# Six transformer sublayers on one core: order of the projection's jobs, grouping of stack loads, width of the relative tables' matmuls, operands of the routing logits, place of the halves

**Profile.** One profiled execution on the slowest core, in us unless ns is written; L12 is line 12 of the kernel. 1 busy time (PEld: TensorE's weight loads), 2 busy tenths in 40 slices (PEclk: granted clock), 3 DMA queues, 4 the chain that ended last, 5 costly groups with the idle time before them and its releaser, 6 DMA issues. The chain is left out here.

```text
span 1990.0 us, 39157 instructions
## 1 busy us (share of the span) xinstructions
PE 1583.8 (80%) x13340; PEld 1256.0 (63%) x13340; DVE 1238.6 (62%) x2421; ACT 799.4 (40%) x1613; POOL 790.9 (40%) x962
## 2 busy tenths in 40 slices
PE   4958867889998588854594799639987999999990
PEld 2536645857765255534353366438877999999990
DVE  4657756266646766744126888455664777777776
ACT  2311112634543143431122266422115777777770
POOL 1332113240002600130431510037885878787870
PEclk8979978589998688875797799759998999999995
DMA  2558915354304733239313632104116666666645
GB/s 92 175 181 213 197 27 158 127 137 117 107 1 135 173 79 74 45 105 301 95 49 95 183 100 78 41 2 146 65 65 223 230 221 221 228 217 233 211 150 211
DMA packets 286766, 274.03 MB, mean 138 GB/s; under 512 B 59034, under 2 KB 263677, under 8 KB 280959
## 3 DMA queue, kind: packets, MB, share of 16 engines
q1 hardware_dynamic: 214839, 222.00, 36.0%
q10 hardware_dynamic: 63072, 28.66, 5.8%
q0 software_dynamic: 8688, 21.16, 2.9%
HBM read 194.74 MB, written 79.35 MB: 138 GB/s over the span
## 5 line engine op out<-in xcount | busy, mean ns | idle before, releaser
L831 DVE TENSOR_REDUCE a_maxima<-psum 128x2 f32<-128x512 f32 x384 | 256.9, 686 | 129.2 <-PE psum L611 69.6
L89 PE MATMUL psum<-e_x_split,e_up_split 128*128 128x256 f32 x2340 | 311.9, 283 | 7.5 <-DVE e_x_split L1824 7.5
L796 ACT ACTIVATE a_probs<-psum 128x512 f32<-128x512 f32 x384 | 224.8, 598 | 230.4 <-PE psum L633 138.6
L89 PEld LDWEIGHTS psum<-e_x_split,e_up_split 128*128 128x128 f32 x2340 | 292.9, 189 | 7.9 <-DVE e_x_split L1824 7.9
L1868 POOL TENSOR_TENSOR e_up_split<-e_up_raw,e_up_split 128x512 fp32r<-128x512 f32 x195 | 252.8, 1297 | 90.0 <-ACT e_up_split L1790 88.2
L1760 PE MATMUL psum<-e_down_split,e_hidden_split 128*128 128x256 f32 x1170 | 173.5, 284 | 0.4 <-DVE e_hidden_split L1850 0.4
L1760 PEld LDWEIGHTS psum<-e_down_split,e_hidden_split 128*128 128x128 f32 x1170 | 152.4, 188 | 0.6 <-DVE e_hidden_split L1850 0.6
L1845 DVE TENSOR_TENSOR psum<-psum,e_silu 128x256 f32<-128x256 f32 x195 | 83.7, 429 | 106.8 <-ACT e_silu L1811 106.7
L1829 DVE TENSOR_TENSOR e_down_split<-e_down_raw,e_down_split 128x256 fp32r<-128x256 f32 x195 | 146.6, 752 | 0.0
L611 PE MATMUL psum<-s_k_stack,s_q_stack 96*128 96x256 bf16 x512 | 120.6, 291 | 29.3 <-DVEq L814 22.5
L1790 ACT ACTIVATE e_up_split<-e_up_raw 128x512 fp32r<-128x512 f32 x195 | 121.4, 624 | 20.7 <-DMA e_up_raw<-in_w_ffn 20.7
(11 more groups left out here) (245 smaller groups left out, 3243.5 us busy)
## 6 DMA issues: line engine op xcount, KB each, us to landing
e_up_raw<-in_w_ffn SPq DMA_DIRECT2D x39, 1280.0 KB, 7.4
e_down_raw<-in_w_ffn SPq DMA_DIRECT2D x39, 640.0 KB, 4.2
s_q_stack<-scr_q SPq DMA_DIRECT2D x192, 128.0 KB, 3.2
s_k_stack<-scr_k SPq DMA_DIRECT2D x140, 128.0 KB, 3.1
scr_q<-p_parts SPq DMA_DIRECT2D x40, 384.0 KB, 2.7
scr_k<-p_parts SPq DMA_DIRECT2D x40, 384.0 KB, 3.1
scr_x<-empty_row ACTq DMA_DIRECT2D x1, 10140.0 KB, 47.1
e_x_pack<-scr_x SPq DMA_DIRECT2D x39, 260.0 KB, 4.8
```

The costliest lines, as they stand in the source:

```text
L89: last = eng.matmul(out, lhs(a, k), rhs(b, k), start=i == 0, stop=i == len(terms) - 1)
L796: act.activation(PB[:, u % PR], st_bank(u), ACT.Exp, scale=0.25).then_inc(S["probs"], 1)
L831: dve.tensor_reduce(MX[:, u // 8, :, u % 8], s_bank(u), AX.X, ALU.max).then_inc(S["s_used"], 1)
```

**Old kernel.**

| what | value |
|---|---|
| time, median of 3 | 1988.12 us (1985.87 to 1990.55) |
| time of the profiled execution | 1991.96 us |
| its span | 1990.0 us |
| PE, DVE, ACT, POOL busy | 80%, 62%, 40%, 40% of the span |
| granted TensorE clock, mean | 0.865 |

**Reference program.**

```python
x = x + conv0(_gn(x))      # L0: linear attention along the columns, plus the same along the rows; 16 heads of 16
x = x + conv1(_gn(x))      # L1: softmax attention over an image, with relative position terms
t = _to_tokens(x)
t = t + attn2(_ln_t(t))    # L2: softmax attention with its own output norm
t = t + ffn2(_ln_t(t))     # 8 experts, the best one of each token
t = t + attn3(_ln_t(t))    # L3: softmax attention
t = t + ffn3(_ln_t(t))     # a shared expert, and the best 4 of 8
...
def _self_attention(x, w_qkv, w_out, heads):
    qkv = x @ w_qkv
    ...
    dots = jnp.einsum('bhie,bhje->bhij', q, k) * d ** (-0.5)
    out = jnp.einsum('bhij,bhje->bhie', dots, v)
    ...
# L1, the relative terms:
rel_h = jnp.einsum('bhwc,hkc->bhwk', rq, Rh)
rel_w = jnp.einsum('bhwc,wkc->bhwk', rq, Rw)
attn = attn + rel_h[:, :, :, :, None] + rel_w[:, :, :, None, :]
...
# L2, the routing:
logits = jnp.einsum('btd,ed->bte', x, Wg)
selected = jnp.argmax(logits, axis=-1)
...
# L3, the routing:
gate = jnp.einsum('bsd,ed->bse', x, Wg) + routing_bias
_, top_idx = jax.lax.top_k(gate, K)
...
probs = jax.nn.softmax(masked_gate, axis=-1)
```

**Change tried.**

- The first projection does the rows (not turned) first and the columns second, and the linear attention takes them in the same order.
- SyncE issues the stack loads of the linear attention after all four spills of a step, no longer two behind each spill.
- `relative` works on units of 2048 tokens: 64 matmuls of 128 columns where there were 128 of 64. ScalarE empties each PSUM bank once, into f32, and makes the first bf16 part from there by halves of 1024 tokens. The stack loads of image 0 come behind the spills of the last unit's first half.
- The routing logits are made with the weights (8 columns) as the loaded operand and 256 tokens moving, copied to SBUF, and turned by transposes of 128 tokens.
- In the norm ahead of the L2 experts the raw tokens are transposed and multiplied; mean and deviation are taken out of the logits afterwards.
- In the norm ahead of the L3 experts both halves of tokens and weights are made (ScalarE and VectorE) that `route` had made (ScalarE and GpSimd), and the routing bias is loaded there.

```diff
@@ -106,7 +106,7 @@
     link(dve.tensor_tensor(r, r, t, ALU.mult))
 
...
@@ -129,10 +129,18 @@
                                                      ph.sem("var_ready"), ph.sem("std_ready"))
         chain, normed = ph.sem("chain"), ph.sem("normed")
         w_loaded, w_hi, w_lo = ph.sem("w_loaded"), ph.sem("w_hi"), ph.sem("w_lo")
-        WG = ph.sbuf("wg", [P, KD, ROUTED]) if wg is not None else None
         if wg is not None:
-            wg_loaded, logits_done = ph.sem("wg_loaded"), ph.sem("logits_done")
-        src = X if gn else U
+            WG = ph.sbuf("wg", [P, KD, ROUTED])
+            LT = ph.sbuf("logits_t", [ROUTED, TOKENS])
+            wg_loaded, logits_done, lt_ready, logits_turned, halved = (
+                ph.sem(s) for s in ("wg_loaded", "logits_done", "lt_ready", "logits_turned", "halved"))
+            lt_bank = lambda b: ps[0:ROUTED, 5 + b % 2, 0:SEQ]
+        if raw:
+            ONES = ph.sbuf("ones", [P, P])
+            CM = ph.sbuf("centre", [P, TILES, ROUTED])
+            SW = ph.sbuf("wg_sum", [P, ROUTED])
+            ones_there, summed = ph.sem("ones_there"), ph.sem("summed")
+        src = X if gn or raw else U
         mean = (lambda t: ME[:, 0, t:t + 1]) if gn else (lambda t: MV[:, t, 0:1])
 
         def pair(b):
...
             def _(pe):
                 def logits(b):
                     pe.wait_ge(evacuated, b + 1)
+                    if b >= 2:
+                        pe.wait_ge(lt_ready, b - 1)
+                    matmuls(pe, lt_bank(b), lambda k: WG[:, k, :], lambda k: RT[:, k, b * SEQ:(b + 1) * SEQ],
+                            KD).then_inc(logits_done, 1)
+
+                def turn_logits(b):
+                    pe.wait_ge(lt_ready, b + 1)
                     for t in (2 * b, 2 * b + 1):
-                        last = matmuls(pe, ps[:, 4, t * ROUTED:(t + 1) * ROUTED], lambda k: RT[:, k, t * P:(t + 1) * P],
-                                       lambda k: WG[:, k, :], KD)
-                    last.then_inc(logits_done, 1)
-
-                if wg is not None:
-                    pe.wait_ge(wg_loaded, 16)
+                        last = pe.transpose(ps[:, 4, t * ROUTED:(t + 1) * ROUTED], LT[:, t * P:(t + 1) * P],
+                                            ident[0:ROUTED, 0:ROUTED])
+                    last.then_inc(logits_turned, 1)
+
                 for b in range(IMAGES):
-                    if wg is not None and b >= 2:
-                        logits(b - 2)
-                    if not gn:
+                    if not (gn or raw):
                         pe.wait_ge(normed, 2 * b + 2)
                     if b >= 4:
...
@@ -180,9 +188,20 @@
                             last = pe.transpose(pair(b)[:, k, j * P:(j + 1) * P],
                                                 src[:, 2 * b + j, k * P:(k + 1) * P], ident[:])
                     last.then_inc(transposed, 1)
+                    if wg is not None:
+                        if b == 1:
+                            pe.wait_ge(wg_loaded, 16)
+                        if b >= 1:
+                            logits(b - 1)
+                        if b >= 2:
+                            turn_logits(b - 2)
                 if wg is not None:
-                    logits(IMAGES - 2)
                     logits(IMAGES - 1)
+                    turn_logits(IMAGES - 2)
+                    turn_logits(IMAGES - 1)
+                if raw:
+                    pe.wait_ge(ones_there, 1)
+                    matmuls(pe, ps[:, 7, 0:ROUTED], lambda k: ONES[:], lambda k: WG[:, k, :], KD).then_inc(summed, 1)
                 if gn:
                     pe.wait_ge(group_in, 1)
...
@@ -190,24 +209,41 @@
 
             @block.scalar
             def _(act):
+                def copy_logits(b):
+                    act.wait_ge(logits_done, b + 1)
+                    act.activation(LT[:, b * SEQ:(b + 1) * SEQ], lt_bank(b), ACT.Copy).then_inc(lt_ready, 1)
+
+                def split_weights():
+                    if splits:
+                        act.wait_ge(w_loaded, 16 * len(loads))
+                    for raw_w, split in splits:
+                        act.activation(split[:, 0], raw_w[:], ACT.Copy).then_inc(w_hi, 1)
+
+                def root():
+                    act.wait_ge(var_ready, 1)
+                    act.activation(SD[:], VE[:], ACT.Sqrt).then_inc(std_ready, 1)
+
                 def evacuate():
                     for b in range(IMAGES):
                         act.wait_ge(transposed, b + 1)
-                        act.activation(RT[:, :, b * SEQ:(b + 1) * SEQ], pair(b), ACT.Copy).then_inc(evacuated, 1)
-                def split_weights():
-                    if splits:
-                        act.wait_ge(w_loaded, 16 * len(loads))
-                    for raw, halves in splits:
-                        act.activation(halves[:, 0], raw[:], ACT.Copy).then_inc(w_hi, 1)
+                        tokens = slice(b * SEQ, (b + 1) * SEQ)
+                        if halves is not None:
+                            act.activation(halves[:, 0, :, tokens], pair(b), ACT.Copy).then_inc(halved, 1)
+                        act.activation(RT[:, :, tokens], pair(b), ACT.Copy).then_inc(evacuated, 1)
+                        if wg is not None and b:
+                            copy_logits(b - 1)
+                        if b == IMAGES // 2:
+                            split_weights()
+                            if raw:
+                                root()
+                    if wg is not None:
+                        copy_logits(IMAGES - 1)
+
+                if not (gn or raw):
+                    root()
+                evacuate()
                 if gn:
-                    evacuate()
-                    split_weights()
-                act.wait_ge(var_ready, 1)
-                act.activation(SD[:], VE[:], ACT.Sqrt).then_inc(std_ready, 1)
-                if not gn:
-                    split_weights()
-                if not gn:
-                    evacuate()
+                    root()
 
             @block.vector
...
@@ -248,6 +284,26 @@
                     else:
                         dve.tensor_scalar(U[:, t, :], X[:, t, :], mean(t), RS[:, t:t + 1],
                                           ALU.subtract, ALU.mult).then_inc(normed, 1)
+                if halves is not None:
+                    for b in range(IMAGES):
+                        tokens = slice(b * SEQ, (b + 1) * SEQ)
+                        dve.wait_ge(evacuated, b + 1)
+                        dve.wait_ge(halved, b + 1)
+                        dve.tensor_tensor(halves[:, 1, :, tokens], RT[:, :, tokens], halves[:, 0, :, tokens],
+                                          ALU.subtract).then_inc(w_lo, 1)
+                for i, (raw_w, split) in enumerate(splits):
+                    dve.wait_ge(w_hi, i + 1)
+                    dve.tensor_tensor(split[:, 1], raw_w[:], split[:, 0], ALU.subtract).then_inc(w_lo, 1)
+                if raw:
+                    made = ps[:, 4, 0:TILES * ROUTED].rearrange("p (t e) -> p t e", e=ROUTED)
+                    each = [P, TILES, ROUTED]
+                    dve.wait_ge(summed, 1)
+                    link(dve.tensor_copy(SW[:], ps[:, 7, 0:ROUTED]))
+                    link(dve.tensor_tensor(CM[:], MV[:, :, 0:1].to_broadcast(each), SW[:].unsqueeze(1).to_broadcast(each),
+                                           ALU.mult))
+                    dve.wait_ge(logits_turned, IMAGES)
+                    link(dve.tensor_tensor(CM[:], made, CM[:], ALU.subtract))
+                    dve.tensor_tensor(made, CM[:], RS[:].unsqueeze(2).to_broadcast(each), ALU.mult).then_inc(normed, 1)
 
...
@@ -311,7 +367,11 @@
 
             return jobs[n // BLOCKS] + (n % BLOCKS,)
 
-        TURNED = BLOCKS * sum(by_columns for _, by_columns, *_ in jobs)
+        def turned_step(n):
+
+            return n < STEPS and part_of(n)[1]
+
+        first_turned = BLOCKS * [by_columns for _, by_columns, *_ in jobs].index(True) if turned else STEPS
...
@@ -343,9 +403,9 @@
                         sp.wait_ge(part3, 4 * n + u + 1)
                         dst = (scr_q, scr_k)[u // 2][:, (u % 2) * P:(u % 2 + 1) * P, tokens]
                         sp.dma_start(dst.rearrange("a p n -> p a n"), PT[:, u, :, :]).then_inc(spilled[u], 16)
-                        first = 4 * (n - 2) + u
-                        if linear is not None and 0 <= first < linear.RING * len(PAIRS):
-                            b, i = divmod(first, len(PAIRS))
+                    if linear is not None and n >= 2:
+                        for pair in range(4 * (n - 2), min(4 * (n - 1), linear.RING * len(PAIRS))):
+                            b, i = divmod(pair, len(PAIRS))
                             for j in range(2):
                                 linear.load(sp, jobs[0][3 + j], b, b, j, i)
...
@@ -423,15 +483,16 @@
                         dst = XS[:, n % 2, :, h * SEQ:(h + 1) * SEQ].rearrange("p k (x y) -> p k x y", y=SIDE)
```

(171 more changed lines are left out.)

1 line of the change is left out of this document (removed).

**After the run.** Faster: a run takes 3.0% less time than it did.

The changed kernel takes 1929.11 us (median of 3, 1927.58 to 1930.06) against 1988.12 us before: ratio 0.9702, 95% interval 0.968 to 0.9724, 59.0 us off. Its profiled execution has a span of 1927.3 us where that of before had 1990.0, at a mean granted clock of 0.898 where it was 0.865.

The account below looks back on a forecast made before the run. Five stretches between barriers, bound by different things (TensorE for the tables), so savings at their ends come off the whole: 23 + 13 + 9 + 3 = 48 us, from 1988 to 1940 us; range 1924 to 1958 with 8 chances in 10.

Parts of the forecast that it names:

- tables 23: Relative tables: half as many records of 128 columns take 27.4 us, not 54.85; with a longer tail, net 23 us off.
- routing and the norm ahead of it 13: Last layer's routing and the norm before it: 16 us off the routing, norm about 3 longer, net 13 off.
- first projection 9: First projection: grouped loads let VectorE keep TensorE's pace, 9 us off, with less turning of columns before the first matmul.
- norm of the L2 experts 3: Routed norm of 30.5 us, TensorE needing 20: transposes no longer wait for statistics, weights must land early; 3 us off.
- The prediction's way to the other side: Strided columns cost twice 64, grouped loads delay spills, longer norm gives back all 16: about 1995 us; slower had chance 0.02.
- 12.8 + 4: Tables' tail after the last matmul: 12.83 us before, some 4 us more for whole-half casts and stack loads.

**Why the prediction was right, and where its terms were not.**

The change made the kernel 59.0 us faster (1988.1 to 1929.1 us, ratio 0.9702), and 48 us were forecast, from four terms: tables 23, routing and the norm ahead of it 13, first projection 9, norm of the L2 experts 3. They came to 22.5, 20.4, 14.0 and 5.2 us. The main causes, each shown with a part of the change put alone into the kernel before:

- The relative tables, 22.5 us. Matmuls of 128 columns in place of 64, half as many, took the kernel alone to 1968.5 us (ratio 0.9899), and the stretch from 67.5 to 45.8 us.
- The routing of the last layer, 16.5 us. With the halves of tokens and weights made ahead of it, and not by GpSimd beside VectorE, the routing fell to 19.6 us and the kernel to 1976.9 us (0.9942), with 3.7 us lost in the norm.
- The first projection, 14.0 us. With the stack loads issued behind the four spills of a step it was 13.7 us shorter, the kernel 1971.2 us (0.992).
- The logits with moving tokens: 3.5 and 2.4 us off the two norms, the kernel 1985.6 us (0.9965).

The four kernels with one part each are 57.8 us faster in all, against 59.0 us with the whole change.

Point by point:

1. *TensorE bounds the tables at 0.214 us for each of 256 records of 64 columns; half the records of 128 columns take 27.4 us; 23 us off.* The bound was right: with ScalarE relieved of 13 us of busy time and the 64 columns kept, the kernel stayed at 0.9999 of its time and the stretch at 66.4 us. That the 22.5 us came out as forecast was luck, as two errors cancelled.

   The first: TensorE took 23.2 us and not 27.4, since its granted clock, which had stayed at 0.50 through 54.9 us of the narrow records, was 0.50 from 324.5 to 328.1 us and 1.00 from 330.1 us on. That shortened the rows' half of the records, from 0.22 to 0.11 us each, so that this half took 9.1 us in all. The columns' half took 14.1 us, 0.22 us for each record at a clock of 1.00, as much as had been forecast for the low clock. Queries 16 elements apart, where rows have 16 side by side, are the difference that the code shows. The prediction's way to the other side, that 128 strided columns cost twice 64, did not come true in the time; but at one and the same clock these records did cost twice those of rows, and no run shows what they cost at 0.50. (The 0.22 us had been read from four transposes in 1.09 us, which makes 0.27 each; it holds from start to start, and the first 16 wide records at 0.50 took it too.)

   The second: 22.1 us passed behind TensorE's last matmul, where 12.8 + 4 were allowed: VectorE and GpSimd had fallen behind, working one after the other at 3.68 us for each half of 1024 tokens. With GpSimd's subtractions given to VectorE the period was 3.12 us and the stretch 39.4 us, though the whole kernel's ratio of 0.9689 (0.9659 to 0.972) does not stand clear of 0.9702.

2. *VectorE's add of 5.91 us and comparison of 9.71 us were slow because GpSimd made the rests (the second halves of tokens and weights); 16 us off the routing.* Right: 16.5 us, and 16.3 with this part alone. In the trace of before, GpSimd's two subtractions ran from 1309.78 to 1318.07 and from 1318.02 to 1326.88; VectorE's add ended at 1318.22 and its comparison at 1327.96. VectorE's operation ends just behind GpSimd's. The Trainium skill, page "SBUF — State Buffer", section "Who interferes with whom", says that a VectorE instruction with two SBUF inputs contends with a GpSimd instruction that reads SBUF, and that whoever is first holds the shared pair of ports for its whole instruction. This case's trace agrees: all of these read two tensors in SBUF, and the late one finished 0.15 us (an add of 0.29 us) and 1.08 us (a comparison of 1.23 us) behind the other's end.

3. *The norm ahead of the L3 experts gets 3 us longer.* This step failed: it got 3.9 us shorter. With the halves moved there and nothing else changed it did get longer, by 3.7 us. Two things were left out. The wide logits let the clock rise (2.4 us off the norm with them alone). And the change puts ScalarE's 3.40 us for the weights behind the fifth image, where it had waited for the weights' DMA and held up every token: in the kernel before the first bank was emptied 11.4 us into the norm, in the changed one after 4.8 us. The order was not run by itself; 27.95 us are 5.2 us less than 31.9 + 3.7 - 2.4, and the earlier start is the likeliest reason of these 5.2, which is argued from the trace and not shown.

4. *Grouped loads let VectorE keep TensorE's pace; 9 us off, with the turning of columns a help.* Mechanism right, size off: 14.0 us. TensorE's gap at the end fell from 22.73 to 9.93 us, where 9 us off would have left 13.7. The turning of columns off the start was no help that shows: 13.7 us came with the columns still first.

5. *The norm ahead of the L2 experts, 3 us off, if its weights land early.* Right sign, 5.2 us. They did not land early: TensorE waited 4.11 us for them, from 858.25 to 862.36. The logits with moving tokens alone gave 3.5 us, at the higher clock, so that the transposes of raw tokens and the rest are left with 1.7; these were not run alone.

Every TensorE record of the tables and the norms had been priced at the low clock; no row of the kernel before showed that the new forms would raise it.

**What to carry to other kernels.**

Where TensorE is busy without a stop and the granted clock still shows 0.50, as here with f32 matmuls of 8 or 64 moving columns under weight loads of 128, give each record more moving columns: 128 for 64 in the tables, and in the logits the small operand loaded and the long one moving. Here there were fewer records and the clock rose, and the tables' strided columns gained by the first alone. Keep GpSimd's tensor operations away from the time in which VectorE has two-input work on the critical path; its slow operations then end just behind GpSimd's. Look at what a queue issues between two stores that somebody waits for: loads that nobody needs yet, put between the spills, cost 13.7 us here.

**What the runs showed of the hardware that was not expected.**

The granted clock did not follow TensorE's busy time as the trace counts it. With 64 moving columns in a record it stayed at 0.50 through 54.85 us of busy time in 54.90; with 128 columns it was at 1.00 within the first 7 us, both in the changed kernel and in that with the new tables alone. With 8 moving columns, and transposes of 128 between them, it stayed at 0.50 through 20.05 of 20.10 us; with 256, in the same norm and with nothing changed but the form of the logits, it was at 0.97 from 5 us on. The Trainium skill, page "TensorE: Matmul & The Clock Gate", section "What's actually happening", says that a gate passes half or all of 2.4 GHz by how busy the array has been recently. The two levels are seen here; a busy time read from the records would have given the high one in both stretches of the kernel before, and the measurement says that it did not.

At a granted clock of 1.00 an f32 record of 128 moving columns took 0.11 us where they were rows of 16 side by side, and 0.22 us where each element lay 16 from the next, under the same loads of 128x128.

A subtraction of 128x1024 took GpSimd 2.12 us in the kernel before, with VectorE idle beside it, and VectorE 1.22 us by itself; side by side, VectorE needed 3.03 us for its own.
